# Heads dispatched to their experts in three groups instead of four, with zero fills, table steps, the q turn and late fetches moved

## Chip, cores and metric

One core of a Trainium2 chip runs the whole program. The metric is the device time of one execution in microseconds (us); the time before is the median of three runs.

## What is computed

The input `x` has 16 x 256 x 512 numbers and the context the same shape; the 256 channels are 32 heads of 8. Cut to what matters:

```python
def xattn(k, v, q, ssm_kernel, D, head_dim):        # k = v = context, q = layernorm(x)
    kv = einsum('bhil,bhjl->bijhl', k_, v_)          # products of channels within a head
    y = irfft(rfft(kv, n=1024) * rfft(ssm_kernel, n=1024))[..., :512]   # causal convolution along L
    out = y + kv * D
    return einsum('bijhl,bhil->bjhl', out, q_)       # weighted by q and summed

def ffn(hidden, router_w, Wa, Wb):                   # 4096 rows of 512, 8 experts, top 2
    rw, sel = top_k(softmax(x / norm @ router_w), 2)
    out = sum_e combine[:, e] * (x @ Wa[e] @ Wb[e])  # 512 -> 128 -> 512 for each expert
x = x + xattn(context, context, layernorm(x), ssm_kernel, D, 8)
x = x + ffn(layernorm(x), router_w, Wa, Wb)
```

The kernel computes an expert's product for the rows that chose it, and for no others.

## The kernel before

A head is one 128 x 512 tile (8 channels x 16 sequences by 512 positions). The program is a hand-written sequence of **slots**, `s = 0, 1, ...`, and every engine walks through the same slots in its own loop; semaphores hold them together.

**A head's first half.** In slot `s` below 32, head `s` is convolved (`convolve`, L655, eight units of matmuls against a Toeplitz matrix), VectorE multiplies each unit by q sums (`weigh`, L837 and L840) and adds the parts in two halves (`sum_pairs`, L851 to L860). In the same slot TensorE turns the next head's context (`turn_c`, L631) and its q (`turn_q`, L641), VectorE makes the next head's products (L807, L813, L814) and q sums (L820, L823), and the head before is turned back (`turn_x2`, L668) and kept by ScalarE (`keep_x2`, L520), and its router logits are computed (`logits`, L681). One PSUM bank, `t_ps`, serves the three turns of a slot, so their order is also the order in which ScalarE and VectorE empty it: context, x2, q before.

**Routing.** Four heads make a quad. In every fourth slot VectorE picks each row's two experts (`route`, 14 dependent steps, L892 to L906), TensorE counts ranks (`ranks`, L691 to L698), VectorE writes the row numbers (`slots`, L916, L919), and GpSimd scatters the normed rows into a DRAM tensor sorted by expert (`scatter`, L440, two indirect DMAs a head).

**Windows.** `WINDOWS = [8, 8, 12, 4]` heads are dispatched together. When a window's last quad has its ranks, VectorE makes a table of 17 steps (`make_table`, L959 to L981): the first 12 (`TAB`) say where each expert's rows end and which rows and expert each tile of 128 rows has, the last five where every row's output will lie. The logits of the next window wait for all 17 (L680), because they overwrite the PSUM bank that the table reads. In `open_window`, at the end of the slot before the window's first tile, SyncE reads the table, issues eight zero fills behind the ends of the experts' regions (L324), waits for them and for the scatters (L328), and only then loads the first tiles' rows. A window of n heads has `2 n + 7` tiles: 23, 23, 31 and 15, 92 in all.

**Expert tiles.** A tile is loaded (L339), turned (`turn_rows`, L713), multiplied by Wa (L724), turned (L730), multiplied by Wb (L739) and stored (L344); ScalarE empties PSUM between (L549, L555, L561, L567). Each of a slot's positions holds an A step (turn) or a B step (multiply). `positions(s)` gives six positions (three tiles) to a slot below 32, four (two tiles) while the second window's tiles run, and eight (four tiles) from slot 32, where no head is convolved. By this plan tiles run from slot 11, and 49 of the 92 have been started when slot 31 ends.

**Fetch and combine.** Once all tiles of a window are stored, GpSimd gathers each head's two output rows (`fetch`, L453, two indirect DMAs of 128 x 512), into two buffers (`GR = 2`) so that a third fetch waits for the first head's `combine` (VectorE, L988, two instructions a head); SyncE then stores the head (L348). Up to one head a slot is fetched below slot 32 and two a slot after; the first window's eight heads are fetched in slots 20 to 27. SyncE issues all its DMAs in program order, so a wait for a head's combine in `store` holds up everything behind it.

**Start.** In slots 0 to 3 SyncE also loads a quarter of Wa and of Wb each, and in slot 2 it writes seven zero fills behind the last region (L378).

## Time and profile before

| | |
|---|---|
| median of 3 runs | 827.38 us (824.91 to 830.96) |
| profiled execution | 821.24 us, span 819.4 us |
| TensorE matmul busy | 675.2 us (82%) |
| VectorE busy | 528.4 us (64%) |
| ScalarE, GpSimd busy | 356.0 us (43%), 195.3 us (24%) |
| moved by DMA | 151.15 MB, mean 184 GB/s |

The profile is of one execution; the span reaches from its first to its last instruction. Busy time is an average over stages that are bound by different things, so the rows below are read stage by stage: slots before the first tile, slots with tiles and convolutions, and what comes after the last convolution.

### The profile page before, as it was taken

What the parts mean: (1) busy time and instruction counts of PE and PEld (TensorE: products, weight loads), DVE (VectorE), ACT (ScalarE), POOL (GpSimd) and SP (SyncE); (2) the same over time, 40 slices, a digit from 0 to 9 for tenths busy, and PEclk for the clock granted to TensorE, in tenths of its full rate; (3) what the DMA queues carried; (4) which work ended last, traced back from release to release, by engine and by line L of the source; (5) the groups of instructions that cost most, each with busy time, mean ns of one, the idle gap of its engine ahead of it and who ended that gap; (6) DMA issues with size and microseconds to landing.
All of it is one profiled execution on the core that took longest, in us unless ns stands there. A gap on an engine that the chain in (4) does not pass through costs nothing.

```text
span 819.4 us, 11826 instructions
## 1 busy us (share of the span) xinstructions
PE 675.2 (82%) x3524; PEld 524.3 (64%) x3524; DVE 528.4 (64%) x1048; ACT 356.0 (43%) x953; POOL 195.3 (24%) x200
## 2 busy tenths in 40 slices
PE   4898789776999999693999998999787994899930
PEld 3666677665877877572778777787565663566620
DVE  2888989976786778762788987888673333000333
ACT  4454345333454555350455644354233552455520
POOL 0000061050005000400108404630502054002443
PEclk9999999989999999896999999999897999799985
DMA  8674352337356444536547744663454489666896
GB/s 257 186 212 133 106 198 70 113 132 213 123 155 233 155 163 149 196 109 201 144 144 243 235 156 164 232 193 117 154 154 137 143 280 319 231 204 218 289 324 194
DMA packets 103389, 151.15 MB, mean 184 GB/s; under 512 B 9440, under 2 KB 49888, under 8 KB 103328
## 3 DMA queue, kind: packets, MB, share of 16 engines
q1 hardware_dynamic: 93088, 116.83, 44.7%
q0 software_dynamic: 10240, 33.56, 12.1%
q8 instruction: 31, 0.51, 0.3%
q14 instruction: 30, 0.25, 0.1%
HBM read 90.77 MB, written 59.59 MB: 184 GB/s over the span
## 4 chain that ended last, share of the span: by engine, by line
PE 58%; DVE 15%; DMA 11%; issue 6%; SPq 4%; ACT 2%; POOL 2%; POOLq 0%; DVEq 0%; ACTq 0%
PE y L655 28%; PE h_ps L724 8%; PE o_ps L739 7%; DMA got<-outputs,out_of 6%; PE xg_ps L713 4%; PE t_ps L631 3%; PE m_ps L681 3%; SPq L324 3%; DVE weighted L854 2%; DVE weighted L851 2%; DMA sorted_rows<-zeros 2%; DVE x L988 2%; PE t_ps L641 2%; DVE qs L820 2%; PE t_ps L668 1%
## 5 line engine op out<-in xcount | busy, mean ns | idle before, releaser
L655 PE MATMUL y<-pair,toep 128*128 128x320 f32 (+1 forms) x1280 | 341.4, 416 | 16.7 <-DVE weighted L840 15.3
L655 PEld LDWEIGHTS y<-pair,toep 128*128 128x128 f32 x1280 | 240.1, 195 | 78.1 <-issue 22.8
L724 PEld LDWEIGHTS h_ps<-wa,xg_turned 128*128 128x128 f32 x736 | 96.0, 198 | 61.2 <-issue 61.1
L988 DVE SCALAR_TENSOR_TENSOR x<-got,share,x 128x512 f32<-128x512 f32 x64 | 48.0, 751 | 118.9 <-DMA got<-outputs,out_of 117.8
L724 PE MATMUL h_ps<-wa,xg_turned 128*128 x736 | 104.7, 287 | 6.0 <-ACT hidden_turned L561 5.7
L840 DVE TENSOR_TENSOR weighted<-y,qs 128x320 f32<-128x320 f32 x128 | 62.5, 488 | 72.7 <-PE y L655 71.4
L415 POOL TENSOR_TENSOR rstd<-ve,minus_half 128x2 f32<-128x2 f32 (+3 forms) x25 | 20.0, 800 | 370.4 <-DVE ve L800 370.4
L453 POOL DMA_INDIRECT got<-outputs,out_of x64 | 75.9, 1185 | 117.4 <-DMA outputs<-yo 63.2
L739 PE MATMUL o_ps<-wb,hidden_turned 128*128 x184 | 101.4, 634 | 0.9 <-ACT yo L567 0.9
L713 PE MATMUL xg_ps<-cst,xg 128*128 128x128 f32 x368 | 59.8, 288 | 48.5 <-DMA xg<-sorted_rows 38.5
L440 POOL DMA_INDIRECT sorted_rows<-xn,slot_of x64 | 80.4, 1256 | 36.5 <-DVE slot_of L919 19.4
L549 ACT COPY xg_turned<-xg_ps 128x512 f32<-128x512 f32 x92 | 53.4, 581 | 74.6 <-PE xg_ps L713 74.4
L489 ACT COPY weighted<-weighted 128x288 f32<-128x288 f32 x64 | 27.1, 424 | 133.9 <-DVE weighted L840 133.9
L713 PEld LDWEIGHTS xg_ps<-cst,xg 128*128 128x128 f32 x368 | 46.4, 152 | 54.4 <-DMA xg<-sorted_rows 40.1
L567 ACT COPY yo<-o_ps 128x512 f32<-128x512 f32 x92 | 54.1, 588 | 51.7 <-PE o_ps L739 50.5
L820 DVE TENSOR_TENSOR qs<-qs 128x1536 f32<-128x1536 f32 x32 | 56.3, 1759 | 31.2 <-ACT qs L484 31.2
L837 DVE TENSOR_TENSOR weighted<-y,qs 128x256 f32<-128x256 f32 x128 | 53.6, 419 | 25.9 <-PE y L655 25.1
L854 DVE TENSOR_TENSOR weighted<-weighted 128x768 f32<-128x768 f32 x64 | 61.3, 958 | 6.1 <-DMA weighted<-in_x_turned_dram 3.9
L851 DVE TENSOR_TENSOR weighted<-weighted 128x768 f32<-128x768 f32 x64 | 60.7, 949 | 0.8 <-ACT weighted L490 0.8
L813 DVE TENSOR_TENSOR pair<-c_in 128x1536 f32<-128x1536 f32 x32 | 56.0, 1750 | 0.1
L520 ACT ACTIVATE x<-t_ps 128x512 f32<-128x512 f32 x32 | 19.1, 597 | 84.3 <-PE t_ps L668 84.3
L631 PEld LDWEIGHTS t_ps<-cst,c_row 128*128 128x128 f32 x256 | 39.5, 222 | 16.8 <-issue 12.9
(100 smaller groups left out, 722.1 us busy)
## 6 DMA issues: line engine op xcount, KB each, us to landing
xg<-sorted_rows SPq DMA_DIRECT2D x92, 256.0 KB, 3.9
outputs<-yo SPq DMA_DIRECT2D x92, 256.0 KB, 3.1
c_in<-in_c_t_dram SPq DMA_DIRECT2D x32, 352.0 KB, 4.8
sorted_rows<-zeros SPq DMA_DIRECT2D x39, 256.0 KB
x<-in_x_t_dram SPq DMA_DIRECT2D x32, 256.0 KB, 5.0
c_row<-in_c_flat_dram SPq DMA_DIRECT2D x32, 256.0 KB, 3.7
toep<-padded_taps SPq DMA_DIRECT2D x32, 256.0 KB, 4.2
weighted<-in_x_turned_dram SPq DMA_DIRECT2D x32, 256.0 KB, 3.3
```

Of the source, the lines that this page charges most:

```text
L440: nc.gpsimd.indirect_dma_start(sorted_x, bass.IndirectOffsetOnAxis(slot_of[:, k, h:h + 1], 0), xn[:, h % XR, :], None).then_inc(s_sc[h % X ...
L453: nc.gpsimd.indirect_dma_start(got[:, h % GR, k, :], None, outputs_of[win], bass.IndirectOffsetOnAxis(out_of[:, k, h:h + 1], 0)).then_inc( ...
L631: turned = pe.matmul(t_ps[:, n * P:(n + 1) * P], c_row[:, n * P:(n + 1) * P], less_sum, start=(n == 0), stop=(n == NB - 1), skip_group_che ...
L655: product = pe.matmul(y_ps[no % YB][:, 0:hi - lo], toep[:, h % 2, (r - n) * P:(r - n + 1) * P], pair[:, h % 2, n, lo:hi], start=(n == 0), ...
L713: turned = pe.matmul(xg_ps[:, n * P:(n + 1) * P], xg[:, t % TR, n * P:(n + 1) * P], ident, start=(n == 0), stop=(n == NB - 1), is_transpos ...
L724: product = pe.matmul(h_ps[:, 0:RANK], xgt[:, n * P:(n + 1) * P], wa_flat[:, bass.ds(offsets[t] + n * RANK, RANK)], start=(n == 0), stop=( ...
L739: pe.matmul(o_ps[:], hidt[:, t % 2, :], wb_flat[:, bass.ds(offsets[t], L)], start=True, stop=True).then_inc(s_o, 1)
L820: nc.vector.tensor_tensor(q[:, :, 0:D0].rearrange("p n (d c) -> p n d c", d=3), repeated(own), shifted(own, B), ALU.add)\
L840: nc.vector.tensor_tensor(wt[:, r, 2 * STRIP + TAIL:W4 + CH // 2], y[:, 0:REC - 2 * CH], q[:, 2 * CH:REC], ALU.mult)\
L851: nc.vector.tensor_tensor(rolled, own, rolled, ALU.add).then_inc(s_sum, 1)
L854: nc.vector.tensor_tensor(rest, rest, rolled, ALU.add).then_inc(s_sum, 1)
L988: added = nc.vector.scalar_tensor_tensor(x[:, h, :], got[:, h % GR, k, :], share[:, k, h:h + 1], x[:, h, :], ALU.mult, ALU.add)
```

## The change

- `WINDOWS = [16, 12, 4]`: tiles are 39, 31 and 15, 85 in all. The first runs from slot 19, so slots 0 to 18 have no tiles. A slot below 32 always has six positions. By the plan 39 tiles (all of the first window) have been started when slot 31 ends; the last tile is stored in slot 43.
- Fetches: the first window's tiles are all stored in slot 32, so no head is fetched before slot 33; then up to four a slot. `EARLY` comes out as 0, so all heads use eight buffers cut from `pair` and `qs`, which are free once the last convolution has been weighed (one wait for that at head 0), and head 8 is the first that waits for a combine. A head is stored at the end of the second slot after its fetch instead of the first.
- Zero fills: `clear_rows` issues them two at a position in the first four positions of the slot before the window opens, instead of all at that slot's end; `open_window` keeps the waits alone.
- The loads of Wa and Wb move from slots 0 to 3 to slots 3 to 6. The seven fills of slot 2 stay.
- The table gets a step 0, `keep_ends`, which copies the counts out of PSUM; the next window's logits wait for that one alone. The 12 table steps come after `weigh(s, 5)`, the last five after `weigh(s, 6)`. `route` is cut in two, five steps after `weigh(s, 5)` and nine after `weigh(s, 6)`.
- `turn_q` and its copies on ScalarE move ahead of `turn_x2`; `turn_x2` and the logits come after `convolve(s, 4)`. The order of `t_ps` in a slot is context, q, x2.

```diff
-TAB, YTAB = 12, 17
+CHOSEN = 5
+TAB, YTAB = 13, 18
-WINDOWS = [8, 8, 12, 4]
+WINDOWS = [16, 12, 4]
+MORE = 8
-    return 8 if s >= H else 4 if opens(1) <= s < opens(2) else 6
+    return 8 if s >= H else 6
-        while j < H and len(some) < (1 if s < H else 2) and done_slot(window_of_head(j)) < s:
+        while j < H and len(some) < (1 if s <= H else 4) and done_slot(window_of_head(j)) < s:
-END = max(SLOTS, len(GATHER)) + 1
+END = max(SLOTS, len(GATHER)) + 2
+EARLY = sum(len(some) for some in GATHER[:H + 1])
+def buffer_of(h):
+    return h % GR if h < EARLY else GR + (h - EARLY) % MORE
...
+            def clear_rows(win, e):
+                if e == 0:
+                    sp.wait_ge(s_tab, YTAB * win + TAB)
+                    ends[win] = loaded(mybir.EngineType.SP, table[0:1, win % 2, 0:E], ROWS - P)
+                sp.dma_start(sorted_x[bass.ds(ends[win][e], P), :].rearrange("p (n c) -> p n c", n=NB), no_row).then_inc(s_zero, 16)
             def open_window(win):
-                sp.wait_ge(s_tab, YTAB * win + TAB)
-                ends = loaded(mybir.EngineType.SP, table[0:1, win % 2, 0:E], ROWS - P)
-                for e in range(E):
-                    sp.dma_start(sorted_x[bass.ds(ends[e], P), :]..., no_row).then_inc(s_zero, 16)
...
+                    for win in range(NW):
+                        if s == opens(win) - 1 and p < E // 2:
+                            clear_rows(win, 2 * p)
+                            clear_rows(win, 2 * p + 1)
...
-                for h in fetched(s - 1):
+                for h in fetched(s - 2):
                     store(h)
...
-                if h >= GR:
-                    pool.wait_ge(s_fin, h - GR + 1)
+                i = buffer_of(h)
+                if h == EARLY:
+                    pool.wait_ge(s_wt, NU * H)
+                if uses_of(h) > 1:
+                    pool.wait_ge(s_fin, max(j for j in range(h) if buffer_of(j) == i) + 1)
...
-                        pe.wait_ge(s_tab, YTAB * window_of_head(h))
+                        pe.wait_ge(s_tab, YTAB * (window_of_head(h) - 1) + 1)
...
+                if following:
+                    turn_q(s + 1)
+                experts(s, 2)
+                if this:
+                    convolve(s, 4)
                 if back:
                     turn_x2(s - 1)
                     logits(s - 1)
-                experts(s, 2)
-                if following:
-                    turn_q(s + 1)
                 experts(s, 3)
...
+                if ended is not None:
+                    keep_ends(ended)
...
+                if choosing:
+                    first_choice((s - 4) // QUAD)
+                if ended is not None:
+                    make_table(ended)
...
+                    weigh(s, 6)
+                if choosing:
+                    second_choice((s - 4) // QUAD)
+                if ended is not None:
+                    find_outputs(ended)
```

## Rows read from the trace of the kernel before

**Rows 1.** The page, chain of work that ended last: shares of the span by engine.
```profile
PE 58%; DVE 15%; DMA 11%; issue 6%; SPq 4%; ACT 2%; POOL 2%; POOLq 0%; DVEq 0%; ACTq 0%
```
**Rows 2.** Busy time by stretch: start:end, us, engines (instructions), TensorE clock, DMA share, GB/s.
```profile
134.43:148.10 13.67, 12.38 (x62) 9.63 (x62) 13.19 (x22) 5.82 (x17) 0.14 (x1) 1.00 0.32 103
291.11:310.32 19.21, 19.21 (x112) 15.51 (x111) 13.46 (x22) 10.09 (x29) 0.12 (x1) 1.00 0.48 161
668.43:684.23 15.80, 12.24 (x74) 8.59 (x74) 3.00 (x4) 7.17 (x18) 7.42 (x8) 1.00 0.98 338
643.68:819.40 175.72, 120.08 (x659) 81.92 (x659) 43.86 (x90) 71.51 (x179) 53.10 (x55) 0.87 0.75 250
```
**Rows 3.** Timeline of VectorE, L813, one a slot: start, us (slots 2, 3, 4, 8).
```profile
52.46 1.75 DVE L813 TENSOR_TENSOR pair<-c_in 128x1536 f32<-128x1536 f32 x1
72.02 1.75 DVE L813 TENSOR_TENSOR pair<-c_in 128x1536 f32<-128x1536 f32 x1
85.70 1.75 DVE L813 TENSOR_TENSOR pair<-c_in 128x1536 f32<-128x1536 f32 x1
...
148.10 1.75 DVE L813 TENSOR_TENSOR pair<-c_in 128x1536 f32<-128x1536 f32 x1
```
**Rows 4.** The same line in slots 12, 13, 14, 18 and 30.
```profile
229.65 1.75 DVE L813 TENSOR_TENSOR pair<-c_in 128x1536 f32<-128x1536 f32 x1
250.37 1.75 DVE L813 TENSOR_TENSOR pair<-c_in 128x1536 f32<-128x1536 f32 x1
271.89 1.75 DVE L813 TENSOR_TENSOR pair<-c_in 128x1536 f32<-128x1536 f32 x1
...
360.22 1.75 DVE L813 TENSOR_TENSOR pair<-c_in 128x1536 f32<-128x1536 f32 x1
...
601.22 1.75 DVE L813 TENSOR_TENSOR pair<-c_in 128x1536 f32<-128x1536 f32 x1
```
**Rows 5.** Timeline of VectorE: first and last step of a quad's choice (14 steps).
```profile
93.45 0.18 DVE L892 TENSOR_REDUCE red<-m_ps 128x4 f32<-128x32 f32 x1
...
96.38 0.17 DVE L906 TENSOR_TENSOR counts<-cst,head_sum 128x8 f32<-128x8 f32 x1
```
**Rows 6.** Timeline of VectorE: first and last step of the third window's table (17 steps).
```profile
576.21 0.14 DVE L959 CAST table<-m_ps 1x8 int32<-1x8 f32 x1
...
581.01 0.18 DVE L981 TENSOR_TENSOR out_of<-of_k,slot_of 128x24 int32<-128x24 f32 x1
```
**Rows 7.** Waits, whole span: engine, line, waited for, us in total, times, longest.
```profile
POOL got L453 <- DVE x L988: 41.4, 17, 6.5
...
PE m_ps L681 <- DVE out_of L981: 15.6, 3, 5.5
```
**Rows 8.** Timeline of TensorE at two window openings: start, us, [idle before].
```profile
384.56 1.11 PE L713 MATMUL xg_ps<-cst,xg 128*128 128x128 f32 x4 [12.58 <-DMA xg<-sorted_rows]
```
**Rows 9.** The same at the third window's opening.
```profile
618.70 1.12 PE L713 MATMUL xg_ps<-cst,xg 128*128 128x128 f32 x4 [7.91 <-DMA xg<-sorted_rows]
```
**Rows 10.** Timeline of TensorE after the last convolution: the last turns of x2, then tiles.
```profile
643.68 0.66 PE L668 MATMUL t_ps<-cst,x_turned 128*128 128x128 f32 x4 [0.98 <-DVE x_turned L860]
...
650.26 0.60 PE L713 MATMUL xg_ps<-cst,xg 128*128 128x128 f32 x4
...
652.88 0.60 PE L713 MATMUL xg_ps<-cst,xg 128*128 128x128 f32 x4
```
**Rows 11.** Timeline of GpSimd after the last scatter: two gathers of the tail.
```profile
668.43 0.99 POOL L453 DMA_INDIRECT got<-outputs,out_of  x1 [0.30 <-issue]
669.72 0.96 POOL L453 DMA_INDIRECT got<-outputs,out_of  x1 [0.30 <-issue]
...
749.55 0.94 POOL L453 DMA_INDIRECT got<-outputs,out_of  x1 [56.38 <-DMA outputs<-yo]
```
**Rows 12.** Tile yo from 640 us on: duration min/median/max, first and last start.
```profile
L567 ACT COPY yo<-o_ps x45: 583/585/599, 641.2 to 787.6; 128x512 f32<-128x512 f32 x45
```
**Rows 13.** The page, DMA issues: KB each, us to landing.
```profile
outputs<-yo SPq DMA_DIRECT2D x92, 256.0 KB, 3.1
```

More of the change, by code:

```diff
@@ L147, with uses_of @@
 GATHER = gathers()
-END = max(SLOTS, len(GATHER)) + 1
+END = max(SLOTS, len(GATHER)) + 2
+EARLY = sum(len(some) for some in GATHER[:H + 1])
+def buffer_of(h):
+    return h % GR if h < EARLY else GR + (h - EARLY) % MORE
+def uses_of(h):
+    return len([j for j in range(h + 1) if buffer_of(j) == buffer_of(h)])
 def fetched(s):
@@ L233, in build @@
         yo = sb("yo", [P, TR, L])
-        got = sb("got", [P, GR, 2, L])
+        got = sb("got", [P, GR, 2 * L])
+        spare = [a[:].rearrange("p i n c -> p (i n c)")[:, k * 2 * L:(k + 1) * 2 * L] for a in (pair, qs) for k in range(MORE // 2)]
+        fetched_to = [(got[:, i] if i < GR else spare[i - GR]).rearrange("p (k n) -> p k n", k=2) for i in range(GR + MORE)]
         y_ps = [bank(f"y{i}") for i in range(YB)]
@@ L267, in build @@
         s_yo = [sem(f"outputs_stored{i}") for i in range(TR)]
-        s_g = [sem(f"outputs_fetched{i}") for i in range(GR)]
+        s_g = [sem(f"outputs_fetched{i}") for i in range(GR + MORE)]
         s_got, s_part, s_fin, s_out = sem("slot_parts"), sem("first_share_added"), sem("head_finished"), sem("stored")
@@ L292, in _ @@
         def _(sp):
-            rows = {}
+            rows, ends = {}, {}
             no_row = zeros[:].unsqueeze(1).to_broadcast([P, NB, P])
@@ L869, in lengths, with wide, masks_of, first_choice @@
                 nc.vector.tensor_scalar(nn2[:, lo:hi], nn2[:, lo:hi], 1e-24, None, ALU.max).then_inc(s_nn, 1)
-            def route(q):
+            def wide(a):
+                return a.unsqueeze(2).to_broadcast([P, QUAD, E])
+            lower = preference.unsqueeze(1).to_broadcast([P, QUAD, E])
+            def masks_of(q):
+                i0 = QUAD * q - FIRST[window_of_head(QUAD * q)]
+                return [masks[:, k, i0:i0 + QUAD, :] for k in range(2)]
+            def first_choice(q):
                 win = window_of_head(QUAD * q)
@@ L874, in route @@
                 done = [0]
-                wide = lambda a: a.unsqueeze(2).to_broadcast([P, QUAD, E])
-                lower = preference.unsqueeze(1).to_broadcast([P, QUAD, E])
-                i0 = QUAD * q - FIRST[win]
-                mask = [masks[:, k, i0:i0 + QUAD, :] for k in range(2)]
+                mask = masks_of(q)
                 def step(ins):
@@ L896, in route, with second_choice, step @@
                 step(nc.vector.tensor_tensor(mask[0], lg[:, 1], wide(red[:, 1]), ALU.is_equal))
+            def second_choice(q):
+                win = window_of_head(QUAD * q)
+                first = STEPS * q + CHOSEN
+                done = [0]
+                mask = masks_of(q)
+                def step(ins):
+                    done[0] += 1
+                    ins.then_inc(s_rt, 1)
+                    dve.wait_ge(s_rt, first + done[0])
                 step(nc.vector.scalar_tensor_tensor(lg[:, 2], mask[0], -HUGE, lg[:, 0], ALU.mult, ALU.add))
@@ L949, in step @@
                     dve.wait_ge(s_tab, first + done[0])
-                dve.wait_ge(s_end, win + 1)
-                ends = m_ps[:, 64:64 + E]
+                ends = ends_sb[:]
                 out = table[0:1, win % 2]
-                count, upto_e, jump, moved = (of_e[:, i] for i in range(4))
+                count, upto_e, jump = (of_e[:, i] for i in range(3))
                 some = full[:, 0:E * n].rearrange("o (e j) -> o e j", j=n)
                 over = passed[0:1, 0:tiles * E].rearrange("o (k e) -> o k e", e=E)
-                chosen = passed[:, 0:2 * n * E].rearrange("p (k i e) -> p k i e", k=2, e=E)
                 ks = cst[0:1, K_K:K_K + tiles]
@@ L973, in make_table, with find_outputs, step @@
                 step(nc.vector.tensor_scalar(out[:, E + MAXT:E + MAXT + tiles], of_k[0:1, 0, 0:tiles], float(E - 1), float(L), ALU.min, ALU.mult))
+            def find_outputs(win):
+                n = WINDOWS[win]
+                first = YTAB * win + TAB
+                done = [0]
+                count, upto_e, moved = of_e[:, 0], of_e[:, 1], of_e[:, 3]
+                chosen = passed[:, 0:2 * n * E].rearrange("p (k i e) -> p k i e", k=2, e=E)
+                def step(ins):
+                    done[0] += 1
+                    ins.then_inc(s_tab, 1)
+                    dve.wait_ge(s_tab, first + done[0])
                 hs = slice(FIRST[win], FIRST[win] + n)
@@ L1021, in _ @@
                     weigh(s, 3)
+                ended = window_of_head(QUAD * quad) if routed and QUAD * quad + QUAD - 1 == last_head(window_of_head(QUAD * quad)) else None
+                choosing = s % QUAD == 0 and 0 <= (s - 4) // QUAD < NQ
                 if routed:
                     slots(quad)
-                    if QUAD * quad + QUAD - 1 == last_head(window_of_head(QUAD * quad)):
-                        make_table(window_of_head(QUAD * quad))
+                if ended is not None:
+                    keep_ends(ended)
                 if following:
```

57 lines of the change are left out of this document (28 added, 29 removed).

## The prediction

> **What bounds the kernel now.** I read the chain of work that ended last first. TensorE holds over half of it, VectorE and DMA most of the rest [rows 1]: no engine bounds the whole span, so I cut it into stages with the busy times by stretch. A slot without tiles takes 13.67 us and VectorE works 13.19 of them: VectorE is the bound there. A slot with three tiles takes 19.21 us, TensorE is never idle and VectorE has 5.7 us to spare [rows 2]. After the last convolution only tiles, fetches and stores are left: 175.7 us at a DMA share of 0.75, with a part in which the DMA engines are full (share 0.98, 338 GB/s) [rows 2].
>
> Then the slot marks, one VectorE instruction a slot [rows 3, 4], give each stage's length: 72.0 us to slot 3, 288.2 to slot 18, 241.0 to slot 30, 42.5 to the last turn of x2 [rows 10], 175.7 to the end; sum 819.4. The waits of TensorE show what windows cost beside tiles: the first tile's rows come late by 12.6 and 7.9 us [rows 8, 9], and the logits after a table wait 15.6 us in three times [rows 7].
>
> **Start to the mark of slot 3.** Slot 2 to slot 3 takes 19.6 us against a plain 13.7 [rows 3]. The seven fills stay in front of that slot's x_turned load, so most of the 5.9 us stays. Only the weights' 1.05 MB and two issues go from the queue ahead of them, 3.1 us at 338 GB/s [rows 2] at most. I take 2.0 off (bounds 0 and 5.9): **70.0 us**. The loads of slots 3 to 6 meet DMA engines that are busy a third of a plain slot [rows 2]; cost 0, and if the cover is gone 3 us each.
>
> **Slot 3 to slot 18, now without tiles.** Four slots with one quad took 62.4 us (85.70 to 148.10) [rows 3], against 4 x 13.67 = 54.7. The choice's 14 steps are 3.1 us [rows 5] of VectorE's own time, and splitting them removes none of it. q copied out earlier can save the short waits around it; I take 61 (bounds 60 and 62.4). One plain slot 13.7, three quads 183, slot 17 with a choice and the row numbers 18.1, slot 18 with the table 20.4. The table is 17 steps in 5.0 us [rows 6] and one copy more; in these slots VectorE has nothing to hide it under, so it is paid at 5.2. The fills now stand ahead of slot 18's row loads on SyncE; two fills at a position hold the x_turned load for at most 1.5 us, taken in full, since slot 2 shows that such a delay reaches VectorE. Sum **237 us** instead of 288.2 (bounds 228 and 247). The 51 us come from 23 tiles and the start of the second window, which leave these slots, with the first opening's 12.6 us [rows 8].
>
> **Slot 18 to slot 30, three tiles in each.** 12 x 19.2 = 230.4. In slots 12 to 14 the old kernel ran a choice beside three tiles: 20.7 and 21.5 us [rows 4], together 3.8 over two slots of 19.2; three times 11. The table in slot 29 falls into VectorE's spare 5.7 us, and the logits no longer wait for it; I take 1.5 (0 with the full cover, 5.2 if it is gone). Sum **243 us** instead of 241.0 (bounds 232 and 256): here more tiles run than before, and the freed waits pay for them. The fetches and combines of eight heads leave these slots, for nothing, because VectorE was not the bound.
>
> **Slot 30 to the last turn of x2.** 42.5 us had the 7.9 of the opening [rows 9]. Now the first window's tiles run on through slot 31 and the second's rows are loaded meanwhile. With one more tile, 2.0 (between (19.2 - 13.7) / 3 = 1.8 [rows 2] and the 2.62 of a tile alone [rows 10]), this is **36.6 us** (bounds 34 and 42).
>
> So the convolutions end at 586.6 us instead of 643.7, 57 earlier.
>
> **The tail.** Here the change speaks against itself. 46 tiles are left where 43 were, and all 32 heads have to be fetched, combined and stored where eight had been. A tile loads and stores 128 x 512 x 4 bytes twice, 0.524 MB; a head's two gathers are 0.524 MB and its store 0.262. With eight fills and eight scatters of 0.262: 46 x 0.524 + 32 x 0.786 + 4.2 = 53.5 MB. The old tail moved 250 GB/s x 175.7 us = 43.9 MB [rows 2]. At the full rate of 338 GB/s 53.5 MB take 158 us, the lower bound. By phases:
> - To the first fetch 24.8 us: GpSimd issues the last quad's scatters first, as now (643.68 to 668.43) [rows 10, 11]. Eight tiles pass at 2.62 us and a pause for the ranks.
> - 16 heads' gathers. Issued every 1.29 us [rows 11] they ask for 203 GB/s, the tiles for 0.524 / 2.62 = 200, the stores on top: more than 338. If the two queues get half each, the gathers take 8.4 MB / 169 = 50 us, and the other half has 8.4 MB for the fills (2.1), the first stores (2.1) and eight tiles (4.2).
> - 15 more tiles to the end of the second window at 2.62, and 3 to leave the pipeline: 42 us; no head can be fetched before.
> - 12 heads against 15 tiles: 6.3 MB / 169 = 37 us, in which 12 tiles pass, and three more at 2.62: 45 us. Their stores stand behind the tiles on SyncE.
> - After the last tile: its store lands in 3.1 us [rows 13], eight gathers take 10.3, the last one lands some 4 us later, the combine takes 1.5 and the store 3: 22 us. Now it is 31 (787.6 to 819.4) [rows 12], because the two buffers make each fetch wait for a combine (41.4 us in all) [rows 7].
>
> Sum 24.8 + 50 + 42 + 45 + 22 = **184 us**, 8 more than now. If SyncE's waits for finished heads slow the tiles to the fetches' pace instead, the two middle phases together come within 4 us of the same. The moved fills spare the wait for row loads at slot 34; that is contained.
>
> How the queues share is the one unknown of weight. In the stretch with gathers the DMA share is 0.98 and TensorE is busy 12.2 of 15.8 us [rows 2]: tiles go on, slower. The Trainium skill says in "DMA: Bandwidth & Descriptors" (Queues, rings and completion order) that each DMA engine takes turns between the queues that have work; by that neither kind starves, the sum above stands and the exclusive rivals below lose. The trace agrees so far as that stretch goes.
>
> The same page (Bandwidth) names 358 GB/s as a core's limit to DRAM; by it the estimate for 53.5 MB would be 149 us, 9 below the bound from the row.
>
> **Sum.** 70.0 + 237 + 243 + 36.6 + 184 = 770.6 us of span. The execution was 821.24 for a span of 819.4, and the median of the runs is 1.0075 times that: (770.6 + 1.8) x 1.0075 = **778 us**, 6% below 827.38.
>
> **Rivals.**
> 1. *The tail overlaps fully.* Tiles keep 2.62 us and the DMA engines are always full: tail 158 to 160, span 746, median 753. For it: eight buffers take away the waits for combines. Against it: heads of the second and third window wait for their own tiles. Chance 0.15.
> 2. *Fetch or tiles, not both.* Tiles stand still while heads are gathered at GpSimd's pace of 2.5 us each: 24.8 + 40 + (22 x 2.62 + 3 = 60) + (30 + 39) + 22 = 216, span 803, median 811. For it: full DMA engines. Against it: TensorE's 12.2 of 15.8 us. Chance 0.10.
> 3. *The moved fills still hold the rows.* SyncE reads the table before the first fill, and the fills stand in one queue with x_turned, context and tile loads. If three openings still cost some 10 us each [rows 8, 9], span 800, median 808. Against it: the first tile of the second and third window comes slots after their fills. Chance 0.05.
> 4. *Slower: fetches keep their old pace and exclude tiles.* From 749.55 to the end 16 heads took 69.9 us, 4.4 each [rows 11]. If 28 heads cost 4.4 each with tiles standing still, the tail is 24.8 + 60 + 39 + 22 + 28 x 4.4 = 269, span 856, median 864. It decides from a tail of 233 us, that is from 3.1 us a head. For it: the four fetches a slot fall where the DMA engines are full. Against it: the old tail's last tiles ran beside fetches. Chance 0.03.
>
> **How the numbers follow.** The forecast holds 0.67 with a range of its own of 762 to 795, from tails of 172 to 195 and some 8 us on the convolutions. The whole range reaches to rival 1 below and to rivals 2 and 3 above: 750 to 809. A difference under 1%, 819 to 836, is about what cannot be told from no change; only mixtures of rivals 2, 3 and 4 fall there. Faster 0.95, same 0.02, slower 0.03.
>
> **What would show it.** The mark of slot 18 near 307 us and of slot 30 near 550; slots 4 to 16 with VectorE full; no idle of TensorE for loaded rows at slots 19 and 32; no wait of the logits on the table; the last turn of x2 near 587; a DMA share over 0.9 while heads are gathered, with tiles slower than 2.62 us; the last output copied out some 22 us before the end. The forecast falls if the tiles in the tail stop (rivals 2, 4), or if three tiles a slot cost more than 19.2 us when 12 such slots follow each other.

## The result and the profile after

The changed kernel takes **743.1 us** (median; 741.1 to 744.8), the kernel before beside it 826.1 us: a ratio of 0.899 (95% interval 0.894 to 0.904), 10% faster where 6% was forecast. It lies below the forecast's 778 and below its range, which began at 750. The profiled execution took 741.11 us for a span of 739.3.

The marks of the slots, from the timeline of VectorE of the kernel after (slots 3, 18 and 30; the instruction is now at L836), answer to [rows 3, 4]:

```profile
66.26 1.75 DVE L836 TENSOR_TENSOR pair<-c_in 128x1536 f32<-128x1536 f32 x1
...
295.57 1.75 DVE L836 TENSOR_TENSOR pair<-c_in 128x1536 f32<-128x1536 f32 x1
...
531.77 1.75 DVE L836 TENSOR_TENSOR pair<-c_in 128x1536 f32<-128x1536 f32 x1
```

The timeline of TensorE gives the last turn of x2 (now L690), and the view of tile yo its last copy out; they answer to [rows 10, 12]:

```profile
566.63 0.65 PE L690 MATMUL t_ps<-cst,x_turned 128*128 128x128 f32 x4 [0.29 <-DVE x_turned L883]
```
```profile
L592 ACT COPY yo<-o_ps x85: 563/585/597, 323.9 to 717.2; 128x512 f32<-128x512 f32 x85
```

So the stages compare like this, in us of span:

| stage | before | forecast | after |
|---|---|---|---|
| start to slot 3 | 72.0 | 70.0 | 66.3 |
| slot 3 to 18 | 288.2 | 237 | 229.3 |
| slot 18 to 30 | 241.0 | 243 | 236.2 |
| slot 30 to the last turn of x2 | 42.5 | 36.6 | 34.9 |
| from there to the end | 175.7 | 184 | 172.7 |
| sum | 819.4 | 770.6 | 739.3 |

Every stage came out shorter than forecast. Busy time by stretch (columns as in [rows 2]): a slot without tiles, the whole tail, its four phases (to the first gather; the first window's gathers; tiles alone; the last tiles beside 12 heads' gathers; one line more for what follows the last tile), and two stretches of 5 us:

```profile
66.26:79.89 13.63, 12.33 (x64) 9.59 (x63) 13.15 (x22) 5.94 (x17) 0.14 (x1) 1.00 0.51 150
...
566.63:739.30 172.67, 129.43 (x699) 88.08 (x699) 56.27 (x107) 76.14 (x191) 74.86 (x75) 0.89 0.86 306
...
566.63:590.11 23.48, 20.26 (x124) 14.64 (x124) 8.08 (x43) 13.83 (x36) 9.35 (x11) 1.00 0.66 224
590.11:632.72 42.61, 32.02 (x154) 22.00 (x154) 19.61 (x26) 15.95 (x40) 33.16 (x32) 0.84 1.03 370
632.72:680.49 47.77, 43.10 (x239) 29.33 (x238) 4.51 (x6) 25.40 (x63) 0.00 (x1) 0.96 0.75 266
680.49:717.20 36.71, 34.04 (x186) 22.11 (x184) 17.40 (x24) 20.39 (x52) 24.63 (x24) 1.00 0.96 341
717.20:739.30 22.10, 0.00 (x0) 0.00 (x0) 6.68 (x9) 0.57 (x1) 7.71 (x8) 0.53 0.81 299
...
630.00:635.00 5.00, 5.00 (x30) 3.28 (x28) 2.91 (x4) 3.00 (x8) 2.25 (x2) 1.00 1.04 408
...
695.00:700.00 5.00, 4.93 (x28) 3.29 (x29) 3.04 (x4) 2.86 (x7) 4.00 (x4) 1.00 1.04 404
```

The plain slot is what it was, 13.63 us against 13.67 [rows 2]. In the tail the DMA engines moved up to 408 GB/s while TensorE was busy all the time; the forecast had taken 338 for the most they do. Four rows of the waits of the kernel after (columns as in [rows 7]):

```profile
POOL pair L478 <- DMA outputs<-yo: 47.8, 1, 47.8
...
PE xg_ps L735 <- issue: 15.8, 6, 5.5
...
POOL qs L478 <- DMA outputs<-yo: 8.4, 1, 8.4
...
DVE qs L843 <- ACT qs L509: 5.7, 1, 5.7
```

Among its fetches GpSimd waits for the second window's tiles (47.8) and for the third's (8.4), and no longer for combines [rows 7: 41.4 us]. VectorE waits once for the copied q. The logits' wait for the table is gone. The second row, TensorE ahead of a tile's turn with nothing that released it, comes back in the last experiments.

### The profile page after: what moved, and what is told of

It reads as the page before. It is cut to its first block, busy times and chain, and to the rows that moved or that the text cites. A ratio compares the mean times of both kernels' runs of the same rounds, so it can differ in the third digit from the quotient of the medians.

```text
span 739.3 us, 11437 instructions
## 1 busy us (share of the span) xinstructions
PE 643.2 (87%) x3417; PEld 496.1 (67%) x3417; DVE 522.1 (71%) x1034; ACT 356.2 (48%) x925; POOL 192.2 (26%) x200
## 4 chain that ended last, share of the span: by engine, by line
PE 60%; DVE 22%; DMA 7%; issue 6%; SPq 3%; ACT 1%; POOL 1%; POOLq 0%; DVEq 0%; ACTq 0%
PE y L679 26%; PE o_ps L761 10%; PE h_ps L746 10%; PE xg_ps L735 5%; DVE weighted L877 4%; DVE weighted L874 3%; PE m_ps L703 2%; PE t_ps L657 2%; DVE qs L843 2%; DVE pair L836 2%; DMA sorted_rows<-zeros 2%; PE h_ps L752 2%; DVE weighted L879 2%; DVE weighted L863 2%; DMA weighted<-in_x_turned_dram 2%
## 5 line engine op out<-in xcount | busy, mean ns | idle before, releaser
L679 PEld LDWEIGHTS y<-pair,toep 128*128 128x128 f32 x1280 | 232.7, 192 | 70.8 <-issue 11.0
L746 PEld LDWEIGHTS h_ps<-wa,xg_turned 128*128 128x128 f32 x680 | 88.4, 196 | 51.6 <-issue 51.6
L746 PE MATMUL h_ps<-wa,xg_turned 128*128 x680 | 96.0, 285 | 0.9 <-ACT hidden_turned L586 0.7
L761 PE MATMUL o_ps<-wb,hidden_turned 128*128 x170 | 94.4, 638 | 0.9 <-ACT yo L592 0.9
L1046 DVE SCALAR_TENSOR_TENSOR x<-pair,share,x 128x512 f32<-128x512 f32 x32 | 24.2, 755 | 76.4 <-DMA pair<-outputs,out_of 75.8
L735 PE MATMUL xg_ps<-cst,xg 128*128 128x128 f32 x340 | 53.0, 280 | 25.2 <-issue 15.8
L592 ACT COPY yo<-o_ps 128x512 f32<-128x512 f32 x85 | 49.7, 585 | 50.2 <-PE o_ps L761 47.7
L735 PEld LDWEIGHTS xg_ps<-cst,xg 128*128 128x128 f32 x340 | 41.3, 145 | 31.7 <-issue 16.8
L508 ACT COPY qs<-t_ps 128x512 f32<-128x512 f32 x32 | 18.7, 585 | 86.8 <-PE t_ps L665 86.8
L836 DVE TENSOR_TENSOR pair<-c_in 128x1536 f32<-128x1536 f32 x32 | 55.9, 1748 | 0.1
L478 POOL DMA_INDIRECT pair<-outputs,out_of x32 | 32.5, 1017 | 57.2 <-DMA outputs<-yo 47.8
L657 PEld LDWEIGHTS t_ps<-cst,c_row 128*128 128x128 f32 x256 | 36.9, 209 | 15.6 <-issue 11.1
```

Of the source, the lines that this page charges most:

```text
L657: turned = pe.matmul(t_ps[:, n * P:(n + 1) * P], c_row[:, n * P:(n + 1) * P], less_sum, start=(n == 0), stop=(n == NB - 1), skip_group_che ...
L679: product = pe.matmul(y_ps[no % YB][:, 0:hi - lo], toep[:, h % 2, (r - n) * P:(r - n + 1) * P], pair[:, h % 2, n, lo:hi], start=(n == 0), ...
L735: turned = pe.matmul(xg_ps[:, n * P:(n + 1) * P], xg[:, t % TR, n * P:(n + 1) * P], ident, start=(n == 0), stop=(n == NB - 1), is_transpos ...
L746: product = pe.matmul(h_ps[:, 0:RANK], xgt[:, n * P:(n + 1) * P], wa_flat[:, bass.ds(offsets[t] + n * RANK, RANK)], start=(n == 0), stop=( ...
L761: pe.matmul(o_ps[:], hidt[:, t % 2, :], wb_flat[:, bass.ds(offsets[t], L)], start=True, stop=True).then_inc(s_o, 1)
L836: nc.vector.tensor_tensor(p[:, :, 0:D0].rearrange("p n (d c) -> p n d c", d=3), repeated(own), shifted(own, B), ALU.mult)
```

## Which part brings it: grouping or moves

Two kernels separate the new groups from everything else: the kernel after with the old windows, and the kernel before with the new ones.

**The moves without the groups.**

```diff
-WINDOWS = [16, 12, 4]
+WINDOWS = [8, 8, 12, 4]
-    return 8 if s >= H else 6
+    return 8 if s >= H else 4 if opens(1) <= s < opens(2) else 6
```

> The changed kernel with the four old windows (8, 8, 12, 4) and the old positions, all the rest as changed. Theory A (the moved steps carry most of the gain, and grouping is worth little more than the seven tiles): slots 11 to 18 get three tiles (+5 us each), slots 19 to 30 two instead of three (-2.3 each), the tail has three tiles less and 22 to 24 heads to fetch instead of 32 (-15): 745 to 758 us. Theory B (the regrouping is the main part, as the stages of the prediction had it): 51 us of slots 3 to 18 come back and the tail is no shorter, 775 us or more.

Measured: 746.7 us, ratio 0.907 (0.901 to 0.913).

**The groups without the moves** (the kernel before).

```diff
-WINDOWS = [8, 8, 12, 4]
+WINDOWS = [16, 12, 4]
-    return 8 if s >= H else 4 if opens(1) <= s < opens(2) else 6
+    return 8 if s >= H else 6
```

> The kernel before with the three windows of 16, 12 and 4 and six positions, none of the moves. Theory A (regrouping and the moves take away the same stalls, so each alone gives most of the gain): the second opening and its table are gone, seven tiles less, but 30 heads go through two buffers at 4.4 us in the tail: 770 to 790 us. Theory B (the regrouping gives next to nothing without the moves): 810 us or more.

Measured: 802.9 us, ratio 0.975 (0.968 to 0.982), between the two expected ranges; neither theory had it. The stages of the four profiles, from the same marks:

| stage | before | groups alone | moves alone | both |
|---|---|---|---|---|
| slot 3 to 18 | 288.2 | 252.8 | 266.1 | 229.3 |
| slot 18 to 30 | 241.0 | 253.6 | 216.8 | 236.2 |
| slot 30 to last x2 | 42.5 | 35.1 | 32.3 | 34.9 |
| tail | 175.7 | 190.2 | 163.3 | 172.7 |
| span | 819.4 | 802.4 | 745.2 | 739.3 |

The groups alone take 17 us off the span, the moves alone 74, and the groups on top of the moves only 6 (3.6 us in the medians, with intervals of the two ratios that overlap). Grouping mainly moves work: 35 us leave slots 3 to 18, and 13 and 15 come back in slots 18 to 30 and in the tail. Most of the gain is the moves'. The next kernels undo them one by one. Their medians add up to 44 us of the 60 that lie between the groups alone and both (56 of 63 in the profiled spans); no kernel undoes two at a time, so the rest is not assigned.

## The moves, one by one

**The q turn behind the turn of x2 again** (TensorE, ScalarE and the waits between them; the rest is the kernel after). The edit also puts units 4 to 6 of the convolution back behind one more tile step each, where the kernel before had them; the change had moved them forward. Without tiles that changes nothing but their place beside the two turns.

```diff
-                if following:
-                    turn_q(s + 1)
-                experts(s, 2)
-                if this:
-                    convolve(s, 4)
                 if back:
                     turn_x2(s - 1)
                     logits(s - 1)
+                experts(s, 2)
+                if following:
+                    turn_q(s + 1)
                 experts(s, 3)
                 if this:
-                    convolve(s, 5)
+                    convolve(s, 4)
...
```

> The changed kernel with the q turn and its copies behind the turn of x2 again, on TensorE and ScalarE. Theory A (the q turn matters where VectorE is the bound): its waits for q's copies come back, 0.4 to 0.5 us in most of the 19 slots without tiles, nothing in the slots with three tiles: 747 to 754 us. Theory B (TensorE's order does not matter): 741 to 746.

Measured: 763.8 us, ratio 0.926 (0.921 to 0.931): 20.7 us more than the kernel after, the largest part of all. Slots 3 to 18 take 242.1 us instead of 229.3 and slots 18 to 30 244.3 instead of 236.2. Where it comes from stands in the timeline of VectorE of this kernel, between the marks of slots 3 and 4:

```profile
69.67 1.76 DVE L845 TENSOR_TENSOR qs<-qs 128x1536 f32<-128x1536 f32 x1 [0.42 <-ACT qs L509]
...
76.84 0.49 DVE L865 TENSOR_TENSOR weighted<-y,qs 128x320 f32<-128x320 f32 x1 [1.11 <-PE y L680]
```

and in its waits from the mark of slot 3 to that of slot 18:

```profile
DVE weighted L865 <- PE y L680: 6.4, 5, 1.6
DVE qs L845 <- ACT qs L509: 5.9, 12, 1.1
DVE weighted L879 <- DMA weighted<-in_x_turned_dram: 0.7, 1, 0.7
```

With the q turn late, VectorE waits 0.4 us for the copied q, and 1.1 for a unit of the convolution: the stretch between these two marks takes 15.2 us and not 13.6. In the whole stage it waits 13.0 us; in the kernel after, from slot 3 to 18, it waits 1.2 us in one place:

```profile
DVE weighted L877 <- DMA weighted<-in_x_turned_dram: 1.2, 1, 1.2
```

Half of this stage's loss stands in slots where the granted clock of TensorE fell. Slots 3 and 11 hold the same work (columns as in [rows 2]):

```profile
67.17:82.33 15.16, 13.86 (x63) 10.98 (x62) 13.28 (x22) 5.83 (x17) 0.14 (x1) 0.89 0.47 139
195.00:208.68 13.68, 12.38 (x63) 9.62 (x62) 13.20 (x23) 5.82 (x17) 0.13 (x1) 1.00 0.33 102
```

Five slots with the clock at 0.89 are 1.2 to 1.5 us longer than the slot of the same kind at 1.00, 6.6 us in all; in the kernel after the clock stays at 1.00 up to slot 16. TensorE was idle for the same 1.22 us shortly ahead of both marks, so why the clock falls in one and not in the other is open.

In slots 18 to 30 the loss stands behind the choices: slots 21, 25 and 29 take 21.5 to 21.6 us, where the kernel after takes 18.9. Whether the q turn or the place of the units makes that, no kernel here tells.

In the kernel before only one slot in four was a "plain" one of 13.67; the others of the quad from 85.70 to 148.10 [rows 3] took 18.1, 15.7 and 14.9. After, they take 17.3, 13.9 and 15.6, and in the next two quads 17.3, 13.9 and 14.4.

**Table and choice in one piece** (the whole table ahead of the products, the choice ahead of `weigh(s, 5)`, logits waiting for the whole table).

```diff
-                        pe.wait_ge(s_tab, YTAB * (window_of_head(h) - 1) + 1)
+                        pe.wait_ge(s_tab, YTAB * window_of_head(h))
...
+                    make_table(ended)
+                    find_outputs(ended)
...
+                if choosing:
+                    first_choice((s - 4) // QUAD)
+                    second_choice((s - 4) // QUAD)
                 if this:
                     weigh(s, 5)
...
```

> The changed kernel with the whole table ahead of the next head's products, logits that wait for all of it, and the choice in one piece ahead of the sixth unit. Theory A (in slots without tiles VectorE's work is the same wherever it stands; in slots with tiles TensorE waits some 5 us for each table and 1 to 2 for each choice): 5 us at slot 29, up to 5 at slot 17, 2 in three slots, 748 to 757 us. Theory B (nothing is gained by the order on VectorE): 741 to 746.

Measured: 752.7 us, ratio 0.913 (0.906 to 0.919), 9.6 us more than the kernel after. Slots 3 to 18 take 9.3 us more: the slots with a choice 18.7 us instead of 17.3, and the stretch between the marks of slots 16 and 17 26.3 instead of 17.5, of which the next gives back 4 (15.3 for 19.3). The granted clock is 0.91 in those slots with a choice, and 1.00 in the kernel after. Slots 18 to 30 take 4.2 more, the table more than all of it: from the mark of slot 28 to that of 29 it is 26.3 us instead of 21.2, while the choice in one piece leaves slots 20 and 24 at 20.8 and 22.7. The wait of the logits is back, for two tables:

```profile
PE m_ps L703 <- DVE out_of L1038: 8.1, 2, 4.5
```

These two moves make 12.8 + 9.3 = 22.1 us of slots 3 to 18, where the groups without any moves took 252.8 - 229.3 = 23.5 more. If the two add, which no kernel here tests, they explain the stage to within 1.4 us.

**All eight fills at the end of the slot.**

```diff
             def open_window(win):
+                for e in range(E):
+                    clear_rows(win, e)
...
-                    for win in range(NW):
-                        if s == opens(win) - 1 and p < E // 2:
-                            clear_rows(win, 2 * p)
-                            clear_rows(win, 2 * p + 1)
```

> The changed kernel with the eight fills of a window again in one go at the end of the slot before it opens. Theory A (with the new grouping the first tile of the second and third window comes slots after the opening, so the place of the fills costs little): 3 us at slot 19, 0 to 3 at slot 31, 3 to 8 at slot 35, 746 to 756 us. Theory B (the place of the fills is what carries the gain, 12.6, 7.9 and 13 us of waits for rows in the kernel before): 765 us or more.

Measured: 747.5 us, ratio 0.906 (0.902 to 0.910), 4.4 more in the median, with an interval that overlaps that of the kernel after. In the profile the slot of the first opening is 2.9 us longer (22.4 for 19.5), and the tail 4.9. The tail has one wait, in the timeline of TensorE, as long as those of [rows 8, 9]:

```profile
627.44 1.12 PE L733 MATMUL xg_ps<-cst,xg 128*128 128x128 f32 x4 [13.49 <-DMA xg<-sorted_rows]
```

**Two buffers for the gathers** (`GR = 2` for all heads).

```diff
-    return h % GR if h < EARLY else GR + (h - EARLY) % MORE
+    return h % GR
```

> The changed kernel with all heads fetched into the two old buffers. Theory A (the pace of fetches in the tail is set by buffers): 4.4 us a head as in the kernel before, so 12 heads take 53 instead of 37 us beside the last 15 tiles, and the end after the last tile goes from 22 to some 30; the first 16 heads press less on the tiles (-8): 753 to 765 us. Theory B (the tail is bound by what the DMA engines move): no change, 741 to 746.

Measured: 751.1 us, ratio 0.911 (0.905 to 0.916), 8.0 more. All of it stands behind the last tile, which is copied out at 716.0 against 717.2; the stretch from there to the end (columns as in [rows 2]):

```profile
716.00:749.60 33.60, 0.00 (x1) 0.00 (x0) 12.03 (x16) 0.58 (x1) 12.79 (x14) 0.55 0.73 249
```

33.6 us instead of 22.1. While tiles run, two buffers do as well as eight: the first 16 heads' gathers are issued over 70 us instead of 42, and the tiles lose nothing by it. Only the last heads pay for the waits on combines.

**The experts' weights in slots 0 to 3 again.**

```diff
-                n = s - 3
+                n = s
```

> The experts' weights (8 DMAs of Wa and Wb) are issued in slots 0 to 3 again instead of slots 3 to 6; the rest is the kernel after. Theory A (these loads beside the first heads' own loads are what made the kernel before reach slot 3 at 72.0 us instead of 66.3): the mark of slot 3 comes at 69 to 72 us, later stages keep their lengths, 746 to 749 us. Theory B (the earlier start comes from the two fills that the start no longer issues): the mark stays within 65.5 to 67.5 us, 742 to 745 us.

Measured: 744.3 us, ratio 0.905 (0.900 to 0.910). The mark of slot 3, from the timeline of VectorE, is where theory A had it; the two fills of theory B do not exist, as both kernels issue seven in slot 2:

```profile
69.20 1.75 DVE L836 TENSOR_TENSOR pair<-c_in 128x1536 f32<-128x1536 f32 x1
```

The loads are 2.9 of the 5.7 us that the start became shorter. In slots 3 to 6 they are not free: with them there, slot 6 takes 15.6 us and not 14.4, with the wait of 1.2 us for x_turned shown above, so by the mark of slot 18 the move is worth 1.8 us. The span is 2.6 longer than the kernel after's; the medians, 1.2 apart, can't tell the two kernels apart, so theory A's time was too high.

## The tail: gathers, transfers, or something else

The tail is 11 us shorter than forecast, 8 of it in its last stretch with tiles. Two kernels change the gathers.

**Gathers of the first window held back** so that a head is fetched with every 1.3 tiles.

```diff
                 i = buffer_of(h)
+                if h < FIRST[1]:
+                    pool.wait_ge(s_tt, 47 + 13 * h // 10)
```

> The changed kernel where head h of the first 16 is fetched only when 47 + 1.3 h tiles are turned, so that the gathers spread over all tiles of the second window. Theory A (the first 16 heads' gathers fill the DMA engines, 370 GB/s over 42.6 us, and then 47.8 us run at 266, so the tiles lose time in the first part that spreading gives back): the 90 us from the first gather to the last store of the second window become 78 to 84, 731 to 738 us. Theory B (only the sum of bytes counts, or the tiles lose their time to something else): 742 to 746.

Measured: 743.5 us, ratio 0.901 (0.895 to 0.906), the kernel after's time. The two phases with 16 heads' gathers and with the rest of the second window's tiles:

```profile
591.55:686.89 95.34, 77.77 (x393) 54.56 (x394) 24.04 (x32) 41.47 (x104) 31.56 (x32) 0.87 0.87 300
```

95.3 us, where the kernel after takes 42.6 + 47.8 = 90.4; this profile is of the longest of four executions, 747.2 us. Spreading the gathers gives the tiles no time back.

**One gather for a head instead of two** (the second expert's row isn't fetched; the combine uses what the buffer holds).

```diff
-                for k in range(2):
+                for k in range(1):
...
-                dve.wait_ge(s_g[i], 32 * uses_of(h))
+                dve.wait_ge(s_g[i], 16 * uses_of(h))
```

> The second of each head's two gathers is left out; the combine reads what lies in the buffer. Theory A (DMA engines are full only beside the first 16 heads; beside the last 15 tiles TensorE is the bound): the 90 us of the first part become 70 to 75, the 37 us of the last 15 tiles stay at 36 to 38, the end after the last tile goes from 22 to 14 to 17. Theory B (the tail is bound by DMA throughout, as the prediction's 338 GB/s had it): the last 15 tiles also get faster in step with their bytes, 37 to 30 us.

Measured: 733.2 us (two executions), ratio 0.889 (0.883 to 0.895). The same two phases together, and the last tiles beside 12 heads:

```profile
589.57:675.36 85.79, 73.50 (x396) 50.28 (x397) 22.99 (x32) 41.87 (x105) 17.12 (x17) 0.94 0.83 286
675.36:711.70 36.34, 33.34 (x181) 21.61 (x180) 17.41 (x24) 19.97 (x51) 12.49 (x12) 1.00 0.73 251
```

Without 16 x 0.262 = 4.2 MB the first is 85.8 us and not 90.4; 70 to 75 had been expected. The second is 36.3 for 36.7: half of the gathers cost the tiles next to nothing there. So the gathers' bytes are only a small part of what bounds these 127 us.

**How many offsets TensorE reads at a time.** In `turn_rows` TensorE reads the weight offsets of eight tiles from the table into its registers, at a window's tile 0, 8, 16 and so on. In the timeline of TensorE after, every pause behind 590 us that nothing released stands at such a tile; where no rows are late, the others are turned every 2.62 us. One more such pause stands in slot 24, at the first window's tile 16:

```profile
413.36 0.63 PE L735 MATMUL xg_ps<-cst,xg 128*128 128x128 f32 x4 [1.73 <-issue]
...
592.48 1.09 PE L735 MATMUL xg_ps<-cst,xg 128*128 128x128 f32 x4 [5.52 <-issue]
...
667.51 0.60 PE L735 MATMUL xg_ps<-cst,xg 128*128 128x128 f32 x4
672.50 0.63 PE L735 MATMUL xg_ps<-cst,xg 128*128 128x128 f32 x4 [2.21 <-issue]
675.15 0.60 PE L735 MATMUL xg_ps<-cst,xg 128*128 128x128 f32 x4
```

The edit changes the number read, here to 16; SyncE has a read of the same kind for the rows.

```diff
-                if k % 8 == 0:
+                if k % 16 == 0:
...
-                    some = loaded(mybir.EngineType.PE, chunk_of(1, win, k, min(8, TILES[win] - k)), (E - 1) * L)
+                    some = loaded(mybir.EngineType.PE, chunk_of(1, win, k, min(16, TILES[win] - k)), (E - 1) * L)
```

> TensorE reads 16 offsets of the table at a time instead of 8. In the profile of the kernel after, behind the last head, TensorE has five gaps that nothing released (5.5, 2.6, 2.4, 2.2 and 1.3 us, 14.0 in all), each before the turn of a window's tile 0, 8, 16, 24 or 32: theory A says that they are these reads, and that they are on the path. Then two of the last window's five reads go (2.4 us and, one of 8 being left out of each pair, about 2 us), and the span falls by 4 to 7 us: 736 to 740 us. Theory B: the read's time goes by its count, so that half as many reads of twice the size cost the same, or the next wait (a row transfer) ends last in their place: 741 to 745 us.

Measured: 747.3 us, ratio 0.907 (0.902 to 0.911): above both ranges, by the median slower.

The same with 4:

> TensorE reads 4 offsets at a time instead of 8: some five reads more behind the last head. Theory A (each read costs TensorE some 2 us of its own and is on the path): 8 to 12 us more, 751 to 755 us, with five new gaps of 2 us before the turns of tiles 4, 12, 20, 28 and so on. Theory B (the cost goes by the count, or other waits hide it): 742 to 746 us.

Measured: 737.7 us, ratio 0.897 (0.892 to 0.902). Neither theory had that: more and smaller reads are faster. The interval lies below that of reads of 16 and overlaps that of the kernel after. With 16 on SyncE too:

> SyncE too reads 16 table entries at a time. SyncE runs ahead of the tiles by up to its ring of buffers, so theory A (only TensorE's reads are on the path) expects no difference to the kernel in which TensorE alone reads 16: within 2 us of it. Theory B (SyncE's reads delay the row transfers, for which TensorE waits 5.6 us in three places behind the last head): 2 to 5 us less than that kernel.

Measured: 748.2 us, ratio 0.908 (0.902 to 0.913), within 1 us of 16 on TensorE alone. Larger reads on SyncE don't show in the time.

The timelines of TensorE say why. At tile 0 of the last window, which has 15 tiles, the read is of 15 offsets in the kernel with 16, and of 4 in the kernel with 4; the second pair of the latter is its tile 8.

```profile
671.37 0.60 PE L735 MATMUL xg_ps<-cst,xg 128*128 128x128 f32 x4
677.99 1.06 PE L735 MATMUL xg_ps<-cst,xg 128*128 128x128 f32 x4 [3.83 <-issue]
```
```profile
665.16 0.60 PE L735 MATMUL xg_ps<-cst,xg 128*128 128x128 f32 x4
668.67 0.63 PE L735 MATMUL xg_ps<-cst,xg 128*128 128x128 f32 x4 [0.72 <-issue]
...
687.69 0.60 PE L735 MATMUL xg_ps<-cst,xg 128*128 128x128 f32 x4
690.89 0.63 PE L735 MATMUL xg_ps<-cst,xg 128*128 128x128 f32 x4 [0.42 <-issue]
```

From the turn before to tile 0 it is 6.62 us with 15 offsets, 4.99 with 8 (above) and 3.51 with 4, against 2.62 without a read; at tile 8 it is 3.20 with 4. So a read costs by its count, and less than in proportion at its small end: 4.0, 2.4 and 0.6 to 0.9 us more. A read costs the slots with convolutions too: from the mark of slot 24 to that of 25 it is 27.9 us with reads of 16, 22.7 with 8, 21.2 with 4, and 20.8 with 2 and with 1. That is most of what the kernel with 16 loses. A new theory follows: the products that still stand in TensorE's queue cover a part of each read. The Trainium skill, "Perfetto Trace Analysis" (Sequencer Loop), says that a sequencer takes one instruction after the other and pushes engine instructions into a queue; by that a read holds up only what stands behind it, and these periods agree, though no row shows the queue itself. Reads of 2 and of 1 tell it from a fixed cost.

> TensorE reads 2 offsets of the table at a time. With reads of 16, 8 and 4 the tile that holds a read took 6.6 to 9.9, 4.1 to 5.2 and 3.2 us from turn to turn in the tail, where one without a read takes 2.62. Theory A (a read costs TensorE by its count, about 0.4 us an offset, and about 1 us of each read is covered by the products that still stand in TensorE's queue): reads of 2 vanish, every tile of the last stretch takes 2.62 us, and with reads of 4 at 737.7 us it becomes 732 to 737 us. Theory B (each read has a fixed cost of some 0.5 us that its count doesn't change): twice as many reads cost 4 to 6 us more than reads of 4, 741 to 745 us.

> TensorE reads 1 offset, one read for each of the 85 tiles. Theory A: as with reads of 2, 732 to 737 us. Theory B: a fixed cost for each read, 746 us or more. Under both the stretch with gathers and fills ahead of it (from the first gather on, about 48 us at 370 GB/s) keeps its waits for row transfers, so that no more than 3 us of the 9 us of such waits go.

Measured: 734.4 us, ratio 0.893 (0.889 to 0.898), and 733.0 us, ratio 0.894 (0.888 to 0.899). There is no fixed cost that shows: with 2, most tiles of the last window that hold a read come 2.7 to 2.8 us after the one before. The waits of TensorE behind 560 us, with reads of 2:

```profile
PE xg_ps L735 <- DMA xg<-sorted_rows: 10.9, 5, 7.9
PE xg_ps L735 <- issue: 3.5, 6, 1.1
```

and with reads of 1:

```profile
PE xg_ps L735 <- DMA xg<-sorted_rows: 13.8, 4, 8.3
PE xg_ps L735 <- issue: 2.1, 4, 0.6
```

In the kernel after these are 5.6 and 14.0. Of 14 us of reads 10 to 12 go, and 5 to 8 come back as waits for row transfers, which grow instead of staying as expected. From the last turn of x2 to the last copy of yo it is 150.6 us after, 146.7 with 4, 143.9 with 2 and 145.6 with 1. In the 42 us of the first gathers TensorE now waits for the rows' transfers more than for reads, and no run here says which other transfer they wait behind.

Reads of 1 or 2 are the fastest kernels here that compute everything: 11% below the kernel before, some 9 us below the kernel after, though the intervals of the three ratios still overlap.

## Why the prediction was too high

The direction, the shape (VectorE full up to slot 18, no opening waits of 12.6 us, the longest for rows being 3.8, a longer tail for the groups) and rivals 2 to 4's weakness were right. The time was 35 us too high, 31 of them in the span, and every term was missed on the same side.

**Slot 3 to 18: 237, measured 229.3.** The failed step is the term for the quads. I kept 61 us of 62.4 for each, counting short waits around q as nearly nothing and a choice cut in two as nothing; they measured 60.4, 59.2 and 59.3, 4.1 us less in all and two of them below the lower bound of 60. The kernels with one move undone show both: the q order (with the clock that falls without it) is worth 2.8 to 3.9 us a quad, the choice cut in two some 1.4. The 1.5 us for fills that hold x_turned did not show, and slots 17 and 18 took 0.6 and 1.1 less. The sentence that gave all 51 us to the 23 tiles and the opening was wrong as an attribution: groups alone take 35.4, moves alone 22.1, and both 58.9. The 12.6 us of [rows 8] aren't in this stage either: they stand at 384.56, behind the mark of slot 18 at 360.22. A part could have been read before: three of four slots of the quad were longer than the plain slot, for which I blamed the choice. VectorE was busy for 57.5 of the 62.4 us, 4.7 more than in four plain slots, so some 3 us of the difference were waiting, and slot 5 ran at a granted clock of 0.89.

**Slot 18 to 30: 243, measured 236.2.** Here I charged 3.8 us for each of three choices beside tiles and 1.5 for the table, 12.6 over 12 x 19.2; it was 5.8. From slot 20 to 28 eight slots took 78.2 + 80.1 us, 4.7 above 8 x 19.2 for two choices, of which 1.9 are TensorE's read in slot 24; slots 28 and 29 took 40.0, 1.6 above two, and the table in slot 29 cost nothing (18.9 us). The price of a choice [rows 4] was of the old order: with the q turn and the units put back, slots 20 and 21 take 20.7 and 21.5 again, as slots 12 and 13 did. The choice in one piece leaves them at 20.8 and 18.9.

**Start: 70.0, measured 66.3.** I took 2.0 off with bounds to 5.9; it was 5.7. The weights' loads are 2.9 of them, near the 3.1 that their bytes gave, and 1.2 of them come back in slot 6, where the prediction had 0; the other 2.8 were not tried.

**Slot 30 to the last turn: 36.6, measured 34.9**, inside its bounds.

**The tail: 184, measured 172.7.** To the first gather 23.5 for 24.8. The 16 heads' gathers and the rest of the second window 90.4 for 92, but not as worked out: the gathers 42.6 instead of 50, since the engines moved 370 GB/s and not 338, and 11 tiles began in them, not 8; the tiles alone 47.8 instead of 42: 16 turns at 2.62 are 41.9, and the rest stands at TensorE's reads of the table, which the sum didn't have. Two errors nearly cancelled. The 12 heads beside tiles: 36.7 for 45, the step that failed. It let all 15 tiles of the last window begin beside these gathers and slowed 12 of them by an equal division of 338 GB/s. Four had been turned before the first of these gathers, from 672.50 on, while the second window's last tiles were still being stored (the third phase above ends at 680.49); the other 11 kept 2.62 us outside TensorE's reads, at up to 404 GB/s. From 672.50 to their last copy at 717.20 the 15 tiles take 44.7 us: the 45 fits them, but 8 us of it lie in the phase before. The old tail fetched 24 heads, not the eight that the prediction set beside 32; the sum doesn't use that. After the last tile 22.1 for 22, which two buffers make 33.6: this step held.

The ceiling of 338 GB/s came from one stretch at a share of 0.98 [rows 2]. A full share does not mean the highest rate: here 341 GB/s go with a share of 0.96 and 404 to 408 with 1.04. That could have been read before, from pieces of 5 us inside that stretch (kernel before, columns as in [rows 2]): 299 GB/s at a share of 1.01, then 392 at 1.03.

```profile
670.00:675.00 5.00, 5.00 (x31) 3.37 (x30) 0.00 (x0) 3.06 (x8) 2.58 (x3) 1.00 1.01 299
675.00:680.00 5.00, 3.40 (x19) 2.18 (x18) 1.53 (x3) 1.97 (x5) 0.26 (x1) 1.00 1.03 392
```

The 358 GB/s that the prediction added from the Trainium skill is the lower one of two figures: its page "HBM Reference" (Specifications (TRN2)) gives about 425 GB/s to a core that streams alone and 358 to each of two. This program runs on one core, and its 404 and 408 lie above the second figure and below the first.

**The range.** Its lower end, 750, is rival 1's 753 with 3 us to spare: a tail of 158 to 160 behind convolutions that end at 586.6. They ended at 566.6. My own lower bounds of the four steps add up to 66.1 + 228 + 232 + 34 = 560, so the forecast's own range kept some 8 us of these 26, and the prediction gives no reason for that. The q order acts in both long steps, 12.8 and 8.1 us, so these two terms move together, and their bounds add. With the tail's own lower end of 172 that makes a span of 732, and the result would have been inside. The factor from execution to median, 1.0075, gave another 3.6 us: it was 1.0027.

## What to carry to other kernels

When one engine bounds a slot, compare its slots of one period with each other, not only with the shortest: the difference that the engine's extra busy time doesn't explain is waiting, and it is paid in every period. Read the granted clock of each slot beside it. Bounds of terms that share a cause add up; keeping a third of their sum made this range too short on one side. Register reads in a loop are worth a try in small portions, issued while the engine's queue still holds work.

## What the runs showed of the chip

- TensorE reading table entries into registers: about 0.3 us an entry, (6.62 - 3.51) / 11, from reads of 15 and 4 at the same tile; reads of 2 and 1 hardly show. No view counts it as busy, and it appears as a wait on "issue".
- The DMA engines moved 404 to 408 GB/s in stretches of 5 us with gathers, loads and stores together, 20% over the 338 GB/s of the stretch of 15.8 us that the prediction took for full; the kernel before moved 392 in a part of that.
- A pause also costs clock: the turn after the 5.5 us pause took 1.09 us and not 0.60, at a granted clock of 0.50 (the lower of its two levels), and in the 42.6 us with the gathers the granted clock was 0.84 on average. After the 2.2 us pause the turn took 0.63.
- Short idle times can cost clock as well: with the q turn late the clock fell to 0.50 from about 67.7 to 71.3 us, after TensorE had been idle for 1.22 us and then did a turn and the logits; after the same idle time at 194 us it stayed at 1.00.
